# A feature-interaction network on one core: every product tile multiplied as plain fp32

## What was changed

`VECTOR` and `TENSOR` make every pair of kind F, in order of position. The weights are copied once to wF; the rounding on ScalarE, the remainders on GpSimd and VectorE, the split of the weights, and their buffers, semaphores and waits go. The ring zF, which had two pairs, has eight. GpSimd's gathers, which stood between remainders by the table `SLOTS`, are now issued in steps 0 to 2 of each block, 13 a step in three parts of which the last follows the addition `add01`. ScalarE's other tasks keep their order within each layer; SyncE's loads are unchanged.

```diff
-VECTOR = {1: "FDPFlPDFlPDFl", 0: "PFPF", 2: "DPFlDPlDPPlDFl"}
-
-TENSOR = {
-    1: "h0 h1 h2 l1 h3 l2 h4 h5 l5 h6 l4 h7 h9 h8 l8 l7",
-    0: "h1 h0 l0 h3 h2 l2",
-    2: "h2 h1 h0 l1 l0 h3 l3 h4 l4 h6 h5 h7 l5 h8 l6 h9 l8 l7",
-}
+VECTOR = {1: "F" * 10, 0: "F" * 4, 2: "F" * 10}
+
+TENSOR = {layer: " ".join(f"h{i}" for i in range(len(kinds))) for layer, kinds in VECTOR.items()}
 HALF_AFTER = [1, 4]
...
-RF, RPZ, RPH, RPL, RDH, RDL = 2, 3, 3, 2, 2, 2
+RF = 8
...
+                def gathers(k, part):
+
+                    lo = FIELDS * (3 * k + part) // 9 if k < 3 else FIELDS
+                    hi = FIELDS * (3 * k + part + 1) // 9 if k < 3 else FIELDS
+                    if not last(b):
+                        for f in range(lo, hi):
+                            gather(f)
...
+                    task("finish2", k)
+                    task("add2", k)
+                    gathers(k, 0)
+                    gathers(k, 1)
+                    task("add01", k)
+                    gathers(k, 2)
...
+                    for layer in LAYERS:
+                        for name in SCALAR_TASKS[layer]:
+                            task(name, k)
...
+                wait_count(dve, s_usedF, st.count("F", n + 1 - RF))
+                nc.vector.tensor_tensor(zF[:rows, n % RF, 0:tiles, :], x0, xk, ALU.mult).then_inc(s_mulF, 1)
...
-                if kind != "F":
-                    weights = [wL, wH] if part == "h" else [wH]
...
+                pe.wait_ge(s_mulF, st.count("F", n + 1))
+                for j in range(tiles_of(layer, pos)):
+                    mm = nc.tensor.matmul(acc[:, stage_n % 2, :], wF[:rows, weight(layer, pos, j)[1], :],
+                                          zF[:rows, n % RF, j, :], start=begin and j == 0,
+                                          stop=end and j == tiles_of(layer, pos) - 1)
+                mm.then_inc(s_usedF, 1)
```

More of the change, by code:

```diff
@@ L28 @@
 LAST0 = 2 * FIELDS
-VECTOR = {1: "FDPFlPDFlPDFl", 0: "PFPF", 2: "DPFlDPlDPPlDFl"}
-TENSOR = {
-    1: "h0 h1 h2 l1 h3 l2 h4 h5 l5 h6 l4 h7 h9 h8 l8 l7",
-    0: "h1 h0 l0 h3 h2 l2",
-    2: "h2 h1 h0 l1 l0 h3 l3 h4 l4 h6 h5 h7 l5 h8 l6 h9 l8 l7",
-}
+VECTOR = {1: "F" * 10, 0: "F" * 4, 2: "F" * 10}
+TENSOR = {layer: " ".join(f"h{i}" for i in range(len(kinds))) for layer, kinds in VECTOR.items()}
 HALF_AFTER = [1, 4]
 TOP3_AFTER = 8
-SCALAR_AT = {
-    "maps2": (1, 4), "rep": (1, 6), "maps1": (0, 1), "top1": (0, 2), "top2": (0, 2), "embD": (2, 0),
-    "dense": (2, 2), "half0": (2, 3), "half1": (2, 5), "top3": (2, 7), "maps0": (2, 8),
-}
-POOL_AT = {
-    "finish2": (1, 3), "add2": (0, 0), "add01": (0, 2),
-}
-RF, RPZ, RPH, RPL, RDH, RDL = 2, 3, 3, 2, 2, 2
+SCALAR_TASKS = {
+    1: ["maps2", "rep", "maps1"],
+    0: ["top1", "top2"],
+    2: ["embD", "dense", "half0", "half1", "top3", "maps0"],
+}
+RF = 8
 DOUBLE = 5
-SLOTS = [
[4 rows of a table removed]
-]
-LATE_SLOTS, EARLY_FROM = 21, 23
-EARLY = sum(SLOTS[EARLY_FROM:])
 LAYERS = (1, 0, 2)
@@ L104, in build @@
         zF = sb("zF", [P, RF, 2, CHUNK])
[L105 to L115, removed]
+        wF = sb("wF", [P, TILES0 + 2 * TILES, P])
         columns = sb("columns", [P, 11])
@@ L142, in build @@
         repP = ps("repP", [P, CHUNK])
-        zD = ps("zD", [P, 2, CHUNK])
         misc = ps("misc", [P, CHUNK])
@@ L160, in build @@
         s_added = sem("s_sym_added")
-        s_wh = sem("s_weights_hi")
-        s_wl = sem("s_weights_split")
+        s_wf = sem("s_weights_ready")
         s_id0 = sem("s_ident_zeroed")
@@ L176, in build @@
         s_mulF = sem("s_mulF")
[L177 to L182, removed]
         s_usedF = sem("s_usedF")
-        s_usedP = sem("s_usedP")
-        s_usedD = sem("s_usedD")
         s_out = sem("s_acc_read")
@@ L245, in multiplied @@
             kind, i = PAIRS[layer][pos]
-            return {"F": s_mulF, "D": s_mulD, "P": s_mulP}[kind], st.count(kind, st.n(kind, layer, i) + 1)
+            return s_mulF, st.count(kind, st.n(kind, layer, i) + 1)
         def gathered(b):
@@ L377, in _ @@
             load_rot(0, 0)
-            sp.wait_ge(s_wl, 3)
+            sp.wait_ge(s_wf, 3)
             load_bcA(0, 0)
@@ L447, in gather @@
                                         ).then_inc(s_gather, 16)
[L449 to L456, removed]
             def finish2(b):
@@ L471, in _ @@
                 gather(f)
-            for i in range(AHEAD["P"]):
-                low(Ahead(), 0, i)
             def body(b):
-                fields = [] if last(b) else list(range(0 if first(b) else EARLY, FIELDS)) + list(range(EARLY))
-                late_slots, late = sum(n > 0 for n in SLOTS[:LATE_SLOTS]), len(fields) - EARLY
-                slots, seen = list(SLOTS), 0
                 if first(b):
[L482 to L500, removed]
+                    pool.wait_ge(s_ids, 32)
+                    pool.wait_ge(s_embD, 1)
+                def gathers(k, part):
[4 more added lines that the diff above has]
+                            gather(f)
                 def task(name, k):
@@ L521, in body @@
                 for k in range(STEPS):
[L522 to L534, removed]
+                    if k == 0 and not first(b) and not last(b):
+                        pool.wait_ge(s_ids, 16 * b + 32)
+                        pool.wait_ge(s_embD, b + 1)
+                    task("finish2", k)
[4 more added lines that the diff above has]
+                    gathers(k, 2)
             run(pool, body)
@@ L545, in split_weights @@
                 for kind, raw, w, rows in weights_of(layer):
-                    dst = (wF if kind == "F" else wH)[:rows, w, :]
-                    a = nc.scalar.activation(dst, raw, ACT.Copy)
-                a.then_inc(s_wh, 1)
+                    a = nc.scalar.activation(wF[:rows, w, :], raw, ACT.Copy)
+                a.then_inc(s_wf, 1)
             split_weights(0)
@@ L554, in _ @@
             split_weights(2)
[L556 to L568, removed]
             def maps(st, layer, b, k):
@@ L574, in maps @@
                 kind, i = PAIRS[layer][ORDER[layer][-1][1]]
-                act.wait_ge({"F": s_usedF, "D": s_usedD, "P": s_usedP}[kind], st.count(kind, st.n(kind, layer, i) + 1))
+                act.wait_ge(s_usedF, st.count(kind, st.n(kind, layer, i) + 1))
                 src = acc[:, n % 2, :]
@@ L613, in _ @@
             act.wait_ge(s_small, 64)
-            for kind, i in PAIRS[0]:
-                if kind != "F":
-                    high(Ahead(), 0, kind, i)
             maps(Ahead(), 0, 0, 0)
@@ L687, in _ @@
             nc.vector.tensor_tensor(symA[:, :, :], symA[:, :, :], symB[:, :, :], ALU.add).then_inc(s_added, 1)
[L688 to L693, removed]
             def multiply(st, layer, pos):
@@ L703, in multiply @@
                 xk = xk[:rows, :].unsqueeze(1).broadcast_to([rows, tiles, CHUNK])
[L704 to L713, removed]
-            def low(st, layer, i):
-                n = st.n("D", layer, i)
-                dve.wait_ge(s_hiD, st.count("D", n + 1))
-                wait_count(dve, s_usedD, st.count("D", n + 1 - RDL))
-                rows = P if layer else ROWS0
-                nc.vector.tensor_tensor(loD[:rows, n % RDL, :, :], zD[:rows, :, :],
-                                        hiD[:rows, n % RDH, :, :].bitcast(F32),
-                                        ALU.subtract).then_inc(s_loD, 1)
+                wait_count(dve, s_usedF, st.count("F", n + 1 - RF))
+                nc.vector.tensor_tensor(zF[:rows, n % RF, 0:tiles, :], x0, xk, ALU.mult).then_inc(s_mulF, 1)
             def run_layer(st, layer, c=None):
@@ L731, in run_layer @@
                     dve.wait_ge((s_xk1, s_xk2)[layer - 1], 2 * st.steps() + 2)
-                pos = lows = 0
-                for op in VECTOR[layer]:
-                    if op == "l":
-                        low(st, layer, lows)
-                        lows += 1
-                        continue
+                for pos in range(len(VECTOR[layer])):
                     if layer == 1 and pos == 0:
@@ L742, in run_layer @@
                     multiply(st, layer, pos)
-                    pos += 1
             run_layer(Ahead(), 0, 0)
@@ L769, in accumulate @@
                     wait_count(pe, s_out, 12 * st.b + stage_n - 1)
-                if kind == "F":
-                    z, ready, used, weights = zF[:rows, n % RF], s_mulF, s_usedF, [wF]
-                elif kind == "P":
-                    z = hiP[:rows, n % RPH] if part == "h" else loP[:rows, n % RPL]
-                    ready, used = (s_hiP if part == "h" else s_loP), s_usedP
-                else:
-                    z = hiD[:rows, n % RDH] if part == "h" else loD[:rows, n % RDL]
-                    ready, used = (s_hiD if part == "h" else s_loD), s_usedD
-                if kind != "F":
-                    weights = [wL, wH] if part == "h" else [wH]
-                pe.wait_ge(ready, st.count(kind, n + 1))
-                terms = [(x[:rows, weight(layer, pos, j)[1], :], z[:, j, :])
```

(10 more changed lines are left out.)

## What the kernel has to compute

```python
for idx, (W, b) in enumerate(params):                  # 3 layers, 128 maps each
    z = jnp.einsum('bhd,bkd,hks->bsd', x0, xk, W) + b[None, :, None]
    z = jax.nn.relu(z)
    if idx != n_layers - 1:
        half = z.shape[1] // 2
        xk = z[:, :half, :]
        direct.append(z[:, half:, :])
    else:
        direct.append(z)
logit = jnp.sum(jnp.concatenate(direct, axis=1), axis=-1)
...
h = jnp.concatenate([z, dense_ctx], axis=1)
h = jnp.maximum(h @ W_top1 + b_top1, 0.0)
h = jnp.maximum(h @ W_top2 + b_top2, 0.0)
y = h @ W_top3
```

## Where the time went without the edit

| | before |
|---|---|
| time, median of 3 | 2867.49 us (2865.53 to 2872.5) |
| span of the profiled execution | 2866.0 us |
| TensorE matmuls | busy 2463.6 us, 86% of the span |
| VectorE | busy 2270.5 us, 79% |
| GpSimd | busy 2144.4 us, 75% |
| ScalarE | busy 1456.7 us, 51% |
| DMA | 482.19 MB, mean 168 GB/s; the main queue 82% of the 16 engines' span |
| granted TensorE clock | 0.94 from 80 to 2840 us, 1.00 from 1500 to 1620 us |
| TensorE's longest waits | for rounded tiles of kind P 215.1 us in 16 times, for their remainders 83.3 us in 77 times |

### Its profile

One profiled execution on the slowest core, in us unless ns is written; L12 is line 12 of the kernel. 1 busy time (PEld: TensorE's weight loads), 2 busy tenths in 40 slices (PEclk: granted clock), 3 DMA queues, 4 the chain that ended last, 5 costly groups with the idle time before them and its releaser, 6 DMA issues.

```text
span 2866.0 us, 33419 instructions
## 1 busy us (share of the span) xinstructions
PE 2463.6 (86%) x8912; PEld 1638.4 (57%) x8912; DVE 2270.5 (79%) x2004; ACT 1456.7 (51%) x1737; POOL 2144.4 (75%) x1379
## 2 busy tenths in 40 slices
PE   0697979979799898979889799897979978799798
PEld 0355646656566565656656566565656656566565
DVE  1587869978788887879778798887879877798796
ACT  1354545645455554545445455545545645456454
POOL 5596858868687786868768688776868867688654
PEclk9899989989999999989889999898999989899899
DMA  5989979798897889889598897988989797897981
GB/s 143 179 167 177 183 145 185 159 188 181 158 195 145 186 169 184 181 164 190 120 186 181 159 194 152 186 171 153 187 162 186 159 185 160 162 191 153 187 182 37
DMA packets 285978, 482.19 MB, mean 168 GB/s; under 512 B 28152, under 2 KB 60606, under 8 KB 285838
## 3 DMA queue, kind: packets, MB, share of 16 engines
q1 hardware_dynamic: 265564, 476.58, 82.0%
q0 software_dynamic: 20384, 5.26, 1.8%
HBM read 471.51 MB, written 13.35 MB: 169 GB/s over the span
## 4 chain that ended last, share of the span: by engine, by line
PE 40%; issue 28%; POOL 23%; DMA 5%; DVE 2%; SPq 1%; ACT 1%; POOLq 0%; ACTq 0%; DVEq 0%
PE acc L784 36%; POOL loP L455 12%; POOL emb L445 9%; DMA bcB<-x_scratch 4%; PE misc L817 1%; PE misc L818 1%; DVE zP L709 1%; POOL sum L508 1%; POOL sum L512 1%; ACT hiP L563 1%; DVE loD L721 0%; DMA emb<-in_tbl,ids_sb 0%; DMA rep<-x_scratch 0%; DVE zD L713 0%; DVE zF L706 0%
## 5 line engine op out<-in xcount | busy, mean ns | idle before, releaser
L455 POOL TENSOR_TENSOR loP<-zP,hiP 128x1024 fp32r<-128x1024 f32 (+1 forms) x576 | 1378.3, 2397 | 524.6 <-ACT hiP L563 502.7
L784 PE MATMUL acc<-zF,wF 128*128 128x512 f32 (+2 forms) x1920 | 939.0, 609 | 38.7 <-DVE zF L706 38.7
L563 ACT ACTIVATE hiP<-zP 128x1024 fp32r<-128x1024 f32 (+1 forms) x576 | 602.7, 1057 | 652.3 <-DVE zP L709 638.5
L445 POOL DMA_INDIRECT emb<-in_tbl,ids_sb x637 | 609.6, 957 | 167.1 <-issue 143.7
L784 PE MATMUL acc<-hiP,wL 128*128 128x512 f32 (+1 forms) x1152 | 547.0, 475 | 215.1 <-ACT hiP L563 215.1
L568 ACT ACTIVATE hiD<-zD 128x1024 fp32r<-128x1024 f32 x448 | 460.2, 1027 | 433.4 <-DVE zD L713 293.9
L721 DVE TENSOR_TENSOR loD<-zD,hiD 128x1024 fp32r<-128x1024 f32 x448 | 547.6, 1222 | 20.3 <-ACT hiD L568 20.3
L784 PEld LDWEIGHTS acc<-zF,wF 128*128 128x128 f32 (+2 forms) x1920 | 368.8, 194 | 310.3 <-issue 263.0
L784 PE MATMUL acc<-loP,wH 128*128 128x512 f32 (+1 forms) x1152 | 425.0, 450 | 85.1 <-POOL loP L455 83.3
L784 PE MATMUL acc<-hiP,wH 128*128 128x512 f32 (+1 forms) x1152 | 463.5, 402 | 0.0
L709 DVE TENSOR_TENSOR zP<-bcB,xk 128x1024 f32<-128x1024 f32 x192 | 227.8, 1214 | 234.1 <-DMA bcB<-x_scratch 233.1
(11 more groups left out here) (50 smaller groups left out, 1705.9 us busy)
## 6 DMA issues: line engine op xcount, KB each, us to landing
bcA<-x_scratch SPq DMA_DIRECT2D x128, 1280.0 KB
rot<-x_scratch SPq DMA_DIRECT2D x192, 546.0 KB
bcB<-x_scratch SPq DMA_DIRECT2D x128, 768.0 KB, 9.9
bcB<-x_scratch SPq DMA_DIRECT2D x128, 512.0 KB
rep<-x_scratch SPq DMA_DIRECT2D x192, 78.0 KB
emb<-in_tbl,ids_sb POOLq DMA_INDIRECT x637
x_scratch<-x0T SPq DMA_DIRECT2D x128, 78.0 KB
w_columns_twice<-in_L_rec_w SPq DMA_DIRECT2D x2, 760.5 KB
```

The costliest lines, as they stand in the source:

```text
L445: pool.indirect_dma_start(emb[:, field, :], None, ins[f"tbl_{field}"][:, :], bass.IndirectOffsetOnAxis(ap=ids_sb[:, field:field + 1], axis ...
L455: nc.gpsimd.tensor_tensor(loP[:rows, n % RPL, :, :], zP[:rows, n % RPZ, :, :], hiP[:rows, n % RPH, :, :].bitcast(F32), ALU.subtract).then_ ...
L563: nc.scalar.activation(hiP[:rows, n % RPH, :, :], zP[:rows, n % RPZ, :, :], ACT.Copy).then_inc(s_hiP, 1)
L784: mm = nc.tensor.matmul(acc[:, stage_n % 2, :], w, x, start=begin and t == 0, stop=end and t == len(terms) - 1)
```

## Forecast, written ahead of the run

TensorE was taken to set the pace: 64 steps at 40.4 us, 2586 us, plus 225 for waits with low clock, 85 for start and end, 100 for top layers and gaps, gave 2996 us; predicted 2995, range 2900 to 3060.

## On the chip

New time over old: 1.087, so slower.

The changed kernel takes 3118.41 us (3117.17 to 3118.95, 4 runs) against 2867.51 us (2865.53 to 2872.5, 4 runs): 1.087 times as long, with a 95% interval of 1.0856 to 1.0887. The profiled execution has a span of 3115.2 us.

A forecast was written before the change was run, and what follows sets the result against it.

The forecast's parts named there:

- the direction: Whole kernel: slower by over 0.3% given 92%, within 0.3% 2%, faster by over 0.3% 6%.
- waits for remainders: On TensorE: its 83 us of waits for remainders were to go with the change.
- The rate: TensorE's products: a plain tile costs 0.86 us, a split one 0.69; a step goes from 35.0 to 40.4 us.
- VectorE would stay ahead: VectorE's products for TensorE: 24 of 1.22 us, 29 us a step, so VectorE stays ahead.
- the sum of what lies between the products: Added to 2586 us of steps: 225 us for waits and low clock, 85 for start and end, 100 for other gaps.
- top layers and gaps: On TensorE outside the steps' products: the top layers and other gaps take some 100 us in all.
- start and end: The start and end of the run: about 85 us together.
- low clock: TensorE behind each wait: 3 us lost at the lower clock, within 15 us x 15 = 225 us.
- The waits of a block: TensorE, per block: about 5 us ahead of the transposes and 7 us for bcB's rows.
- The wait ahead of the transposes: New, about 5 us: the last five gathers of 0.96 us stand behind an addition that needs layer 1's end.
- the wait for bcB: In step 2 bcB's second part loads behind the layer-0 rows; a wait of 7 us stays, where TensorE stood 14.53.
- The way to a faster kernel: Gathers land early and no wait per block is left: 2586 + 185, about 2770 us; no chance of its own given.

## Review

### Why the direction was right and the time was not

The main cause of the slower time is TensorE's longer work. A plain fp32 tile occupies TensorE for 0.858 us, the three fp32r products for 0.69 us, and 2048 tiles (32 in each of 64 steps) changed from one to the other. With three fp32r products put back for those tiles (all of the product itself, without low terms), and everything else of the changed kernel left as it was, the time fell from 3118 to 2845 us: 273 us, more than the whole loss of 251 us. Relieving VectorE, GpSimd and ScalarE of the rounding and the remainders, with the gathers in their new place, was worth only the difference, about 20 us (2865 us for the kernel before, 2845 us for this run). The two were not parted: the 83 us of waits for remainders went, and a wait for the gathers of 99 us came in that run.

- The rate was foreseen at 0.86 us for a plain tile and 40.4 us a step. It measured 0.858 us, and 161.4 us for 4 steps. The Trainium skill, "FP8 and Floating Point Precision", section "TensorE Precision Notes", lists true fp32 as four passes of the array. "TensorE: Matmul & The Clock Gate" of the Trainium skill, section "Wait — 56ns, not 53.3ns?", gives 215.7 ns from start to start for 512 columns at the 2.4 GHz clock. An estimate of four such passes is 863 ns, and the trace's 858 ns agrees within 1%. For one fp32r product the trace has 0.231 us, 7% more than those 215.7 ns.
- That VectorE would stay ahead with 24 products of 1.22 us was right: VectorE was busy 56% of the span. Of the three waits per block two go back to data that came late to it or to ScalarE, and the third to the place of a copy in ScalarE's order.
- The step that failed is the sum of what lies between the products: four of its terms (waits, top layers and gaps, start and end, low clock) were sized too small. The time came to 3118 in place of 2995 us, outside the range of 2900 to 3060. By term:
  - The waits of a block, put at 5 + 7 us, measured 5.3 + 8.1 + 1.3 = 14.7 us: 40 us more over 15 blocks. The third was not foreseen. It comes as layer 1's first products wait for xk1, the maps of layer 0, whose copy stands behind the copy of y in ScalarE's order (y at 1609.11, xk1 at 1609.40, first product at 1610.97, TensorE at 1612.24 us). This is read from the timelines and the program, and was not tested.
  - The top layers, transposes and other gaps, put at 100 us, measured 8.3 us a block, or 125 us over 15 blocks.
  - Start and end, put at 85 us, measured 77.5 us to the first product, 13.3 us of waits in the first block, and 19.4 us behind the last product: 110 us.
  - The low clock was put at 3 us behind each wait, but the sum adds 3 us once a block. It measured 1.9 us behind the first wait and 2.3 us on average behind the second, 4.2 us a block: 18 us more over 15 blocks. These four are 108 us (40 + 25 + 25 + 18) of the 119 us by which the span exceeded the forecast sum; the rest is not assigned.
- The wait ahead of the transposes was placed correctly: the gathers behind an addition ended late, and with all gathers issued in the first two steps of a block, and none in the third, the time fell by 113 us to 3006 us. The price of it was more than its 5.3 us, since 1.9 us at the lower clock hang on it. That its size, put at 5 us, came out at 5.3 us is in part luck: the working took the five gathers at 0.96 us each, their busy time, where their starts are 1.25 us apart, and it named neither the copy of embD behind them (1.33 us) nor the products that TensorE still has in that time.
- That the wait for bcB (the field rows of pairs 5 to 9) remained because the second part of its load stands behind the layer-0 rows was also right: with that load moved ahead of them the wait vanished. But the move was worth 99 us, where the wait and the low clock behind it had cost some 156 us (8.1 + 2.3 us in 15 blocks), for the rows it overtook became late in their turn.
- The way to a faster kernel that the prediction named, no wait left in a block, was put at about 2770 us. With the gathers issued earlier and that load moved ahead, which takes both waits away, the kernel took 2912.57 us. A shorter wait for rep, the last of the layer-0 rows, had come in: 47 us, and 20 us of low clock behind it. The other 76 us are of the size of the terms that the sum had too small (25 and 25 us) and the wait for xk1 (20 us).

What the range should have held is the size of the terms that were not read from rows: "top layers and other gaps" and "start and end" were round numbers. The timeline of the kernel before has 79.6 us to the first product, 14.1 us of waits in the first block and 18.4 us behind the last product: 112 us for "start and end", where 85 was taken.

### What to carry to other kernels

Fewer and simpler instructions on three engines are worth what those engines' waits cost the pacing engine: here some 1394 us less of GpSimd's busy time, with much less on the other two, bought 20 us together with a new order of the gathers that brought a wait of its own. Before a split product is replaced by a plain one, multiply the difference of start-to-start distances by the number of tiles (0.858 - 0.69 us times 2048, or 344 us) and hold it against the waits that the split causes (83 us). And a queue whose engine issues in program order passes each late producer on to every transfer behind it; a swap in it helps only by the difference of the two waits (99 us here, where the wait taken away and the low clock behind it had cost some 156 us).

### What the runs showed of the hardware

- Waits of 2.3 to 4.1 us on TensorE, behind the 16 small records of a top layer, were followed by the lower clock in some blocks and not in others. With both waits of a block taken away, one of 2.61 us was followed by 3.44 us at 0.54. With the load alone moved ahead, 50 records behind a wait of 2.32 us took 23.35 us, and behind one of 3.06 us in the next block 21.66 us. Behind waits of 1.34 us nothing was lost (134 records in 57.62 us, 0.430 us each). In the changed kernel a wait of 6.26 us was followed by 3.56 us at 0.50. "TensorE: Matmul & The Clock Gate" of the Trainium skill, section "What's actually happening", has two levels, 1.2 and 2.4 GHz. The rows agree: 0.50 behind the wait and 1.00 in the next stretch.
- Gathers issued back to back start 1.25 us apart (0.94 us and 0.30 us of issue), which is more than the busy time of one. In one block of the changed kernel, GpSimd stood 8.98 us between two of them while the DMA moved 218, then 124, then 3 GB/s in stretches of 5 us; the next block had no such hole. Its cause was not tested.

The hole, from GpSimd's timeline of the changed kernel:

```profile
1511.23 0.96 POOL L410 DMA_INDIRECT emb<-in_tbl,ids_sb  x1
1521.16 0.94 POOL L410 DMA_INDIRECT emb<-in_tbl,ids_sb  x1 [8.98 <-issue]
```
